# Cross-attention block: the opening reordered, and the softmax maxima sent to the key-query operand pair by pair

**Profiler page.** How to read it: one execution, slowest core, us unless ns; L and a number is a source line. 1 busy time by engine, 2 the same in 40 slices (tenths; PEclk the granted TensorE clock), 3 DMA queues, 4 the chain that set the end, 5 groups by cost and what they waited for, 6 DMA issues and landing times.

```text
span 370.9 us, 6098 instructions
## 1 busy us (share of the span) xinstructions
PE 351.5 (95%) x2280; PEld 273.5 (74%) x2280; DVE 240.4 (65%) x415; ACT 172.6 (47%) x224; POOL 79.4 (21%) x71
## 2 busy tenths in 40 slices
PE   7979978899899999999999999999999999979996
PEld 7755456388757887688758895788768875769896
DVE  4892494668837786478856894688657863483451
ACT  2574515564365445554546445544554454531320
POOL 7479300720050001700060004500150020001000
PEclk9999999999999999999999999999999999999999
DMA  7774234147304652258105740365225800520101
GB/s 247 289 203 79 73 99 85 48 88 164 85 33 114 137 101 72 90 111 161 60 32 125 174 104 30 102 122 124 75 90 106 163 7 30 125 28 2 57 2 57
DMA packets 26645, 36.08 MB, mean 97 GB/s; under 512 B 6091, under 2 KB 15103, under 8 KB 26367
## 3 DMA queue, kind: packets, MB, share of 16 engines
q1 hardware_dynamic: 25328, 33.78, 37.4%
q10 hardware_dynamic: 1039, 1.37, 1.1%
q0 software_dynamic: 256, 0.63, 0.6%
HBM read 7.93 MB, written 4.19 MB: 33 GB/s over the span
## 4 chain that ended last, share of the span: by engine, by line
PE 66%; DVE 10%; SPq 9%; DMA 7%; ACT 5%; issue 2%; ACTq 0%; DVEq 0%
PE ps L975 23%; PE ps L914 16%; PE ps L928 8%; SPq L302 8%; PE ps L1004 5%; PE ps L803 4%; PE ps L943 4%; DMA q_stack<-max_inv 3%; DMA x<-in_x 3%; PE ps L829 3%; DVE neg_max L604 2%; PE ps L843 2%; DVE h_lo L659 2%; ACT probs L508 2%; ACT h_full L528 1%
## 5 line engine op out<-in xcount | busy, mean ns | idle before, releaser
L508 ACT ACTIVATE probs<-ps 77x1024 f32<-77x1024 f32 x64 | 61.7, 1018 | 64.8 <-PE ps L1004 64.7
L975 PE MATMUL ps<-w_hi,h_hi 128*128 128x256 f32 x256 | 75.8, 296 | 2.5 <-DVE h_lo L659 2.2
L975 PE MATMUL ps<-w_hi,h_lo 128*128 128x256 f32 x256 | 72.1, 282 | 0.0
L975 PE MATMUL ps<-w_lo,h_hi 128*128 128x256 f32 x256 | 72.0, 281 | 0.0
L528 ACT ACTIVATE h_full<-ps,par 128x512 f32<-128x512 f32 x64 | 43.5, 688 | 48.8 <-PE ps L914 48.7
L975 PEld LDWEIGHTS ps<-w_hi,h_hi 128*128 128x128 f32 x256 | 48.2, 188 | 20.9 <-issue 16.3
L604 DVE TENSOR_REDUCE neg_max<-ps 128x8 fp32r<-128x616 f32 x64 | 47.9, 791 | 10.0 <-PE ps L843 9.9
L975 PEld LDWEIGHTS ps<-w_lo,h_hi 128*128 128x128 f32 x256 | 48.2, 188 | 0.1
L975 PEld LDWEIGHTS ps<-w_hi,h_lo 128*128 128x128 f32 x256 | 48.2, 188 | 0.0
L914 PE MATMUL ps<-x2t_hi,w_hi 128*128 128x512 f32 x128 | 40.9, 401 | 0.7 <-ACT h_full L528 0.7
L353 POOL TENSOR_TENSOR var_eps<-mv,eps 128x4 f32<-128x4 f32 x8 | 1.8, 221 | 185.7 <-DVE mv L580 185.7
(11 more groups left out here) (96 smaller groups left out, 520.1 us busy)
## 6 DMA issues: line engine op xcount, KB each, us to landing
q_stack<-qt_hi SPq DMA_DIRECT2D x64, 128.0 KB, 2.8
x<-in_x SPq DMA_DIRECT2D x8, 512.0 KB, 3.5
q_stack<-qt_lo SPq DMA_DIRECT2D x32, 128.0 KB, 2.6
out<-x SPq DMA_DIRECT2D x7, 512.0 KB, 2.9
q_stack<-max_inv SPq DMA_DIRECT2D x8, 256.0 KB, 4.3
h_full<-o_raw SPq DMA_DIRECT2D x14, 128.0 KB, 2.6
h_lo<-o_raw SPq DMA_DIRECT2D x14, 128.0 KB, 2.6
h_full<-max_inv SPq DMA_DIRECT2D x7, 256.0 KB, 4.3
```

Of the source, the lines that this page charges most:

```text
L508: act.activation(probs[0:NK, g % PTR, :, :], PAIR[g % 2][0:NK], ACT.Exp, scale=SCALE).then_inc(S["exp_ready"], 1)
L975: last = pe.matmul(BANK[CD[s]][:, q * D:(q + 1) * D], h[a][:, f, (2 * s + q) * P:(2 * s + q + 1) * P], w2[w][:, f, :], start=(f == 0 and q ...
```

**Timings so far.**

| | before |
|---|---|
| median of 3 runs | 374.67 us (373.48 to 375.89) |
| profiled execution, its own time | 372.64 us |
| its span in the profile | 370.9 us |
| mean granted clock of TensorE | 0.999 |
| busy TensorE matmul / VectorE / ScalarE / GpSimd | 351.5 / 240.4 / 172.6 / 79.4 us |
| DMA of the maxima to `q_stack`, 256 KB, issue to landing | 4.3 us (median of 8) |
| DMA of 128 KB of queries to `q_stack`, issue to landing | 2.8 us (high part), 2.6 us (low part) |

**Computes.**

```python
def layernorm(x, gamma, beta):
    mu = jnp.mean(x, axis=-1, keepdims=True)
    var = jnp.mean(jnp.square(x - mu), axis=-1, keepdims=True)
    return (x - mu) * jax.lax.rsqrt(var + LN_EPS) * gamma + beta

# q_x (4, 1024, 256), kv_x (4, 77, 256), 16 heads of 16, float32
q = layernorm(q_x, ln_q_g, ln_q_b) @ Wq.T
kv = layernorm(kv_x, ln_kv_g, ln_kv_b) @ Wkv.T
q = q.reshape(B, Nq, H, HD).transpose(0, 2, 1, 3)
kv = kv.reshape(B, Nk, 2, H, HD).transpose(2, 0, 3, 1, 4)
k, v = (kv[0], kv[1])
attn = jax.nn.softmax(jnp.einsum('bhqd,bhkd->bhqk', q, k) * scale, axis=-1)
out = jnp.einsum('bhqk,bhkd->bhqd', attn, v)
out = out.transpose(0, 2, 1, 3).reshape(B, Nq, D)
x = q_x + out @ Wo.T + bo
h = jax.nn.silu(x @ W1.T + b1)        # 1024 hidden units
x = x + h @ W2.T + b2
```

**Change tried.**

- Loads: the key and value weights (`wkv`) move from ScalarE's queue at the start to SyncE's queue behind the first rows; ScalarE issues the output weights and the two bias rows after it has scaled the query weights.
- VectorE in the opening: the statistics and the normalisation of the second rows move behind the first maxima. The low part of the query weights and the query bias come ahead of the low part of the first rows, and `k_diag` ahead of the low part of the keys. TensorE computes the query bias ahead of the first transposes, in another PSUM bank.
- Second chunk: its transposes and its projection move into the first core, which is written out in full on TensorE. VectorE makes both parts of its rows and queries; before, ScalarE made the high parts.
- Maxima: for every chunk, eight DMAs of one pair of heads each (2 partitions, 512 columns) replace one DMA that broadcast to all eight pairs. Each `pair_scores(g)` waits for its own one. `pick`, which selects the rows, is changed to match.
- The numbers of filler transposes (`keep_busy`) are changed: some are added, some removed.

```diff
...
         x_loaded = [sem(f"x_loaded_{u}") for u in range(2)]
+        max_row_loaded = [sem(f"max_row_loaded_{g}") for g in range(NP)]
         sums_loaded, o_loaded, inv_rows_loaded, inv_loaded = (
...
         FIRST = (0, 0)
-        Q_DMAS = 3 * QPT + 1
+        Q_DMAS = 3 * QPT
         SPLITS = ((0, 0), (0, 1), (1, 0))
...
             sp.wait_ge(x_loaded[0], 16)
+            sp.dma_start(wkv_raw, wkvT).then_inc(S["wkv_loaded"], 16)
             sp.dma_start(xs[1][:], x_d[1]).then_inc(x_loaded[1], 16)
...
                 sp.wait_ge(S["mt_ready"], upto(front, 1, 1))
-                sp.dma_start(f32(q_stack[3:P:8, :, :]), f32(neg_max_t).unsqueeze(1).broadcast_to([H, NP, C])
-                             ).then_inc(S["q_stack_loaded"], 16)
+                for g in range(NP):
+                    sp.dma_start(f32(q_stack[3:P:HALF, g, :]), f32(neg_max_t[g:H:NP, :])
+                                 ).then_inc(max_row_loaded[g], 16)
...
                 pool.affine_select(out=pick[:], in_=pick[:], compare_op=ALU.not_equal, fill=1.0, base=-(HALF * e + 3),
-                                   pattern=[[-8, NP]], channel_multiplier=1).then_inc(S[after], 1)
+                                   pattern=[[0, NP]], channel_multiplier=1).then_inc(S[after], 1)
...
             norm(FIRST)
-            norm(SECOND)
             pool.wait_ge(S["mask_ready"], 1)
...
             add_bo(FIRST)
+            norm(SECOND)
             lo(w1[1][:], w1_raw, f32(w1[0][:]), "w1_hi_ready", "w1_lo_ready")
...
             act.dma_start(par[:], params).then_inc(S["par_loaded"], 16)
-            act.dma_start(wkv_raw, wkvT).then_inc(S["wkv_loaded"], 16)
-
-            act.wait_ge(S["ctx_loaded"], 16)
-            act.dma_start(wo_raw, woT).then_inc(S["wo_loaded"], 16)
-            act.dma_start(bo_row[:], bo_d).then_inc(S["rows_loaded"], 16)
-            act.dma_start(b2_row[:], b2_d).then_inc(S["rows_loaded"], 16)
...
+            act.wait_ge(S["ctx_loaded"], 16)
+            act.dma_start(wo_raw, woT).then_inc(S["wo_loaded"], 16)
+            act.dma_start(bo_row[:], bo_d).then_inc(S["rows_loaded"], 16)
+            act.dma_start(b2_row[:], b2_d).then_inc(S["rows_loaded"], 16)
+
             for k in range(KT):
...
             queries_hi(FIRST, PROJ)
-            turned_hi(SECOND, CD_BANKS)
             act.wait_ge(S["wo_loaded"], 16)
...
                         turned_x2(prev)
-                    if second(nxt) and g == 1:
-                        queries_hi(nxt, CD_BANKS)
...
+            def turned_hi_lo(c, banks, k):
+                dve.wait_ge(S["xt_ps"], upto(c, KT, k + 1))
+                dve.tensor_copy(xt[0][:, k, :], banks[k]).then_inc(S["xt_hi_ready"], 1)
+                turned_lo(c, banks, k)
+
+            def queries_hi_lo(c, banks, t):
+                dve.wait_ge(S["q_ps"], upto(c, KT, t + 1))
+                dve.tensor_scalar(qt[0][:, t, :], banks[t], q_bias[:, t:t + 1], None, ALU.add
+                                  ).then_inc(S["q_hi_ready"], 1)
+                queries_lo(c, banks, t)
+
             dve.wait_ge(S["ctx_mv"], B)
...
             normalise(FIRST)
-            stats_of(SECOND)
-            for k in range(KT):
-                turned_lo(FIRST, TURNED, k)
-            mean_var(SECOND)
...
                                          ).then_inc(S["wq_lo_ready"], 1)
+            dve.wait_ge(S["qb_ps"], 1)
+            dve.tensor_copy(q_bias[:], PROJ[1][:, 0:KT]).then_inc(S["qb_ready"], 1)
+            for k in range(KT):
+                turned_lo(FIRST, TURNED, k)
...
                 dve.wait_ge(S["kd_hi_ready"], t + 1)
-                dve.tensor_tensor(k_split[1][:, t, :], BANK[CD[t]][:, 0:B * NK], f32(k_split[0][:, t, :]),
-                                  ALU.subtract).then_inc(S["kd_lo_ready"], 1)
                 kd = f32(k_split[0][:, t, 0:NK])
...
                                   ).then_inc(S["k_diag_ready"], 1)
-            dve.wait_ge(S["qb_ps"], 1)
-            dve.tensor_copy(q_bias[:], BANK["A"][:, 0:KT]).then_inc(S["qb_ready"], 1)
-            normalise(SECOND)
+            for t in range(KT):
+                dve.tensor_tensor(k_split[1][:, t, :], BANK[CD[t]][:, 0:B * NK], f32(k_split[0][:, t, :]),
+                                  ALU.subtract).then_inc(S["kd_lo_ready"], 1)
             for t in range(KT):
...
             turned_max(FIRST)
-            for k in range(KT):
-                turned_lo(SECOND, CD_BANKS, k)
+            stats_of(SECOND)
+            mean_var(SECOND)
+            normalise(SECOND)
...
                 if second(nxt):
-                    for t in range(KT):
-                        queries_lo(nxt, CD_BANKS, t)
+                    for k in range(KT):
+                        turned_hi_lo(nxt, CD_BANKS, k)
                 save_o(core, 0)
...
                 save_o(core, 1)
+                if second(nxt):
+                    for t in range(KT):
+                        queries_hi_lo(nxt, CD_BANKS, t)
                 if down is not None:
...
             pe.wait_ge(S["ident_ready"], 1)
-            keep_busy(BANK["D"], 44)
+            keep_busy(BANK["D"], 40)
             for k in range(KT):
...
-            def project_q(c, banks):
+            def project_q(c, banks, ts=(0, 1)):
                 pe.wait_ge(S["xt_lo_ready"], upto(c, KT, KT))
-                for t in range(KT):
+                for t in ts:
                     for n, (w, a) in enumerate(SPLITS):
...
-            keep_busy(BANK["D"], 8)
+            pe.wait_ge(S["wq_loaded"], 16)
+            pe.wait_ge(S["par_loaded"], 16)
+            for t in range(KT):
+                for k in range(KT):
+                    last = pe.matmul(PROJ[1][:, t:t + 1], wq_raw[:, k, t * P:(t + 1) * P],
+                                     par[:, BQ + k:BQ + k + 1], start=(k == 0), stop=(k == KT - 1))
+            last.then_inc(S["qb_ps"], 1)
+            keep_busy(BANK["D"], 6)
             for k in range(KT):
...
-            pe.wait_ge(S["wq_loaded"], 16)
-            pe.wait_ge(S["par_loaded"], 16)
-            for t in range(KT):
-                for k in range(KT):
-                    last = pe.matmul(BANK["A"][:, t:t + 1], wq_raw[:, k, t * P:(t + 1) * P],
-                                     par[:, BQ + k:BQ + k + 1], start=(k == 0), stop=(k == KT - 1))
-            last.then_inc(S["qb_ps"], 1)
             pe.wait_ge(S["wq_lo_ready"], KT)
+            pe.wait_ge(S["qb_ready"], 1)
             project_q(FIRST, PROJ)
-
-            pe.wait_ge(S["kd_lo_ready"], KT)
-            for k in range(KT):
-                turn_x(SECOND, CD_BANKS, k)
-            pe.wait_ge(S["qb_ready"], 1)
...
             project_v(3)
-            project_q(SECOND, CD_BANKS)
+            pe.wait_ge(S["kd_lo_ready"], KT)
+            keep_busy(BANK["D"], 12)
...
                         pe.wait_ge(S["exp_ready"], upto(core, NP, g - 1))
+                    pe.wait_ge(max_row_loaded[g], upto(core, 16, 16))
                     for e in range(2):
...
                 if first(core):
+                    keep_busy(BANK["D"], 6)
+                    for k in range(KT):
+                        turn_x(SECOND, CD_BANKS, k)
+                    pair_scores(2)
+                    pair_scores(3)
                     pe.wait_ge(S["v_ready"], B)
-                    keep_busy(BANK["B"], 10)
+                    values(core, 0)
+                    pair_scores(4)
+                    pair_scores(5)
+                    values(core, 1)
+                    pair_scores(6)
+                    project_q(SECOND, CD_BANKS, (0,))
+                    pair_scores(7)
+                    project_q(SECOND, CD_BANKS, (1,))
+                    values(core, 2)
+                    return
                 down_tile(2)
...
                     pair_scores(2 * j + 1)
-                    if first(core) and j == 1:
-                        keep_busy(BANK["B"], 4)
                     values(core, j - 1)
-                    if first(core) and j >= 2:
-                        pe.wait_ge(S["q_lo_ready"], upto(SECOND, KT, KT))
-                        keep_busy(BANK["C"], 6)
                     down_tile(4 + j)
...
```

**After the run.** New time over old: 1.0235, so slower.

| | before | after |
|---|---|---|
| median | 374.7 us | 383.41 us (381.16 to 385.93, 4 runs) |
| ratio to before | | 1.0235 (95% interval 1.016 to 1.0309) |
| profiled execution, own time / span | 372.64 / 370.9 us | 381.16 / 379.4 us |
| mean granted clock of TensorE | 0.999 | 0.978 |
| first maxima begin to be copied | 28.16 us | 27.77 us |

What follows compares the result with a forecast made beforehand. The prediction took TensorE to bound 110 to 310 us and a chain through VectorE and the maxima transfer to bound the opening. Last value products 4.5 us earlier; 374.67 less 4.6 is 370.1 us, range 367.3 to 373.0 us.

Steps and rivals of the forecast that it cites:

- nothing is to be gained there, but time won in the opening is carried to the end: Between 110 and 310 us: TensorE busy for 198.98 of 200 us, so only time won in the opening counts.
- The first maxima were to be copied 2.9 us earlier: In the opening: the first maxima reach their copy at about 25.3 instead of 28.16 us, a gain of 2.9 us.
- 0.5 us had been hoped for from moving a load: At the start: with `wkv` behind the first rows, these land perhaps 0.5 us earlier.
- the first projection: In the opening: it waited for the weights' low part, which moves earlier, and so starts some 2 us earlier.
- The transfer of a pair's maxima: Before the first pair scores: a small transfer takes about 2.5 us, where the 256 KB broadcast takes 4.3 us.
- The first pair scores: Start of the first core: first pair scores at about 28 instead of 33.14 us, 5 us earlier.
- The step that failed: First core: second rows' normalisation ends about 1.3 us after the exponentials could use the next scores, giving back some gain.
- The other side: At 26 to 31 us: eight issues per chunk and thinner TensorE work cost the gain; 376 us; slower given 0.06.
- the gain was 2.5 us, not 4.6: Whole kernel: 4.6 us taken off 374.67 us, giving 370.1 us.
- the last value products of the first core: End of the first core: last value products at 39 instead of 43.43 us, 4.5 us earlier.

**Why the prediction was wrong.**

The main cause of the 8.7 us is a hold between two engines. The change moved the second rows' normalisation to 31.6 us, where GpSimd was about to begin two operations of 4.5 us each on the low parts of the MLP weights. The first two of the four normalisations waited, each through one of them, and took about 4.5 us each in place of 0.41; the four took 9.75 in place of 1.37 us, on the chain. The normalisation is four VectorE operations from SBUF to SBUF, and such an operation stood still until the GpSimd operation that had started before it was over. With one wait that makes GpSimd start those operations 1.5 us later, behind the normalisation, and all the rest of the change in place, the kernel took 371.67 us, against 383.41 with the change and 374.16 before (ratio to before 0.9933, interval 0.9912 to 0.9954). With the same GpSimd work cut in eight, all four normalisations took 1.35 to 1.37 us each, and one GpSimd operation that nothing used, added to the kernel before, stretched a VectorE product from 0.79 to 3.81 us and cost 4.8 us.

Point by point:

- From 110 to 310 us "nothing is to be gained there, but time won in the opening is carried to the end": right, with its sign turned. The kernel was 9.0 us behind at the second chunk's first maxima, and the profiled spans differ by 8.5 us.
- The first maxima were to be copied 2.9 us earlier, at 25.3 us. They came at 27.77 us in the profile of the change and at 26.15 us in that of the change with the GpSimd wait, where the clock didn't fall on the way, a gain of 0.4 and 2.0 us. Two terms were too large. The statistics of the first rows began at 6.98 in place of 7.05 us, where 0.5 us had been hoped for from moving a load, since VectorE works first on the context rows, on which it began at 5.27 in place of 5.33 us. And the first projection began at 14.76 in place of 16.38 us, a gain of 1.6 us in place of 2, since TensorE had the keys' matmuls ahead of it until then.
- The transfer of a pair's maxima was estimated at 2.5 us in place of 4.3. In the run with the GpSimd wait the first pair scores waited for it and began 2.75 us behind the copy (29.58 against 26.83 us). The mechanism is right. The first pair scores came there at 29.58, not at 28; with the change as it was, at 30.71 us, behind filler transposes that began later.
- **The step that failed:** "the second rows' normalisation now ends about 1.3 us after the exponentials could use the next scores". It put the operations of VectorE at their usual durations wherever they stood. In place of those 1.3 us, the normalisation ended at 41.35 us and ScalarE waited 10.82 us for the next scores; once GpSimd waited, it ended at 31.36 us and ScalarE waited 0.84 us. The trace of before held the warning: GpSimd's 9.13 us of work on the same weights from 28.48 us, into which the plan moved four operations that work from SBUF to SBUF. The Trainium skill, "SBUF — State Buffer", section "Who interferes with whom", counts the copy, the cast and `tensor_scalar` among the operations that can take the shared pair of ports, and operations with two SBUF inputs where GpSimd reads SBUF; the runs agree for both beside long GpSimd operations, with 4.59 us for a `tensor_scalar` of 0.41 and 3.81 us for a product of 0.79, but not beside the short one that the last section shows.
- The other side was named (376 us by a lower clock and the issues of the small transfers), but only part of it came true. The clock cost about 2.7 us of the profiled span: 1.6 us by a fall at 21 us, and 1.1 us behind the normalisation, as a consequence of the hold. Both are differences to the run with the GpSimd wait. The eight issues ran beside other work and bounded nothing that the chain of waits shows up to 85 us.
- Even without the hold the gain was 2.5 us, not 4.6: at the second chunk's first maxima 2.1 us (43.12 against 45.25). Some of the missing part is the late first maxima and pair scores, above: the last value products of the first core began at 40.27 in place of 43.43 us, 3.2 us earlier where 4.5 were forecast. Another 1.0 us went behind them, where VectorE made both parts of the second chunk's queries (40.38 to 41.92 us) ahead of its last copies: 2.85 us to the second chunk's first maxima in place of 1.82. The forecast of 4.6 us itself is 0.1 us more than the 4.5 us that its steps come to, and no step gives this.

The range of 367.3 to 373.0 us is where the kernel lands once GpSimd waits (371.67 us); the time of the change itself lay 10 us above it.

**What to carry to other kernels.**

When work moves in time, look up what the other engines do at its new place, not only whether it is on the path there: a short VectorE operation between SBUF tiles can take the length of the long GpSimd operation that started just before it. Give GpSimd's long operations a wait behind such work, or put them where VectorE reads PSUM. A change that loses far more than its own terms is first searched for an operation whose longest duration is ten times its median.

**What the runs showed of the hardware.**

- GpSimd's hold on VectorE's operations between SBUF tiles is by whole operations and alternates. With two GpSimd operations of 4.5 us, two of four VectorE operations were held, for 4.5 us each; with eight of 1.26 us all four were, 5.18 us together. VectorE operations with an input in PSUM were untouched beside such GpSimd operations (0.69 us for a cast, 0.47 us for a difference).
- Not every GpSimd operation holds. In the kernel before, four `tensor_scalar` operations on the context rows, from SBUF to SBUF, took 1.35 us in all, though the last two of them began and ended while GpSimd's 1.08 us operation on 128x4 elements was on record. The product for `k_diag` kept its 0.79 us beside the next operation of that kind, too. What sets the two kinds of GpSimd operation apart wasn't tested.

```profile
8.78 1.35 DVE L617 TENSOR_SCALAR o_raw<-o_raw,ctx_mv,ctx_rstd 77x256 f32<-77x256 f32 x4
9.30 1.08 POOL L355 TENSOR_TENSOR rstd<-var_eps,neg_half 128x4 f32<-128x4 f32 x1
```

- One GpSimd operation that nothing used, in the kernel before, cost 4.8 us in all; the normalisation behind it began 2.4 us later, and the clock stood at 0.50 afterwards.
- The price of a hole in TensorE's work is not told by its length. After the hole of 9 us the half clock lay mostly in the hole itself and cost 1.1 us of work; after one of 4 us, with the GpSimd work in eight pieces, it lay on the work behind it and cost 4.7 us. And of two executions with the same work up to 21 us, one had the clock cut to half there and the other had not, a difference of 1.6 us.
